# Reordering the step of a software-pipelined adapter, attention and decoder kernel, with one addition moved from ScalarE to VectorE

**Trace summary.** One profiled execution on the slowest core, in us unless ns is written; L12 is line 12 of the kernel. 1 busy time (PEld: TensorE's weight loads), 2 busy tenths in 40 slices (PEclk: granted clock), 3 DMA queues, 4 the chain that ended last, 5 costly groups with the idle time before them and its releaser, 6 DMA issues.

```text
span 379.7 us, 14907 instructions
## 1 busy us (share of the span) xinstructions
PE 356.6 (94%) x5714; PEld 271.1 (71%) x5714; DVE 280.0 (74%) x422; ACT 286.4 (75%) x599; POOL 257.4 (68%) x291
## 2 busy tenths in 40 slices
PE   3999779999999999999999999989999989999875
PEld 3565656777777877767777777777777767787652
DVE  0674879788888778876878888768888876887621
ACT  2735394988888888896888888688889886877852
POOL 6653485877788877775878777777877776742321
PEclk9999678999999999999999999999999999999998
DMA  7649354355455555555556555445555655333311
GB/s 227 249 149 307 124 159 161 99 173 172 160 170 175 181 172 190 190 188 170 166 179 190 182 181 169 138 140 188 190 188 190 183 166 170 105 113 107 121 57 55
DMA packets 44632, 62.60 MB, mean 165 GB/s; under 512 B 6780, under 2 KB 23674, under 8 KB 44314
## 3 DMA queue, kind: packets, MB, share of 16 engines
q10 hardware_dynamic: 13104, 32.85, 25.7%
q1 hardware_dynamic: 31466, 28.86, 24.9%
HBM read 36.41 MB, written 16.89 MB: 140 GB/s over the span
## 4 chain that ended last, share of the span: by engine, by line
PE 83%; issue 4%; DMA 3%; DVE 3%; ACT 2%; ACTq 2%; POOL 1%; SPq 1%; POOLq 0%; DVEq 0%
PE ps_k L403 17%; PE ps_k L447 14%; PE ps L391 13%; PE ps_g L428 8%; PE ps_f L375 8%; PE ps_g L415 8%; PE ps_h L354 7%; PE ps_g L437 4%; DMA bk<-ct 2%; PE ps_g L380 2%; DMA cols<-columns 1%; ACTq L551 1%; PE ps_h L359 1%; PE ps_h L281 1%; POOL wk L774 1%
## 5 line engine op out<-in xcount | busy, mean ns | idle before, releaser
L774 POOL TENSOR_TENSOR wk<-w3s,bc 128x512 f32<-128x512 f32 x28 | 35.6, 1272 | 56.8 <-ACT pa L572 56.8
L403 PE MATMUL ps_k<-wk,x 128*128 128x256 f32 x256 | 67.3, 408 | 3.0 <-POOL x L748 1.9
L447 PE MATMUL ps_k<-su,wo 128*128 128x256 f32 x256 | 64.0, 391 | 1.1 <-ACT wo L609 1.1
L403 PEld LDWEIGHTS ps_k<-wk,x 128*128 128x128 f32 x256 | 48.2, 198 | 19.6 <-issue 13.9
L391 PE MATMUL ps<-x,w 128*128 128x256 f32 x256 | 61.5, 384 | 0.0
L748 POOL TENSOR_TENSOR x<-x,yc 128x512 f32<-128x512 f32 x32 | 41.1, 1284 | 17.8 <-DVE yc L949 17.8
L447 PEld LDWEIGHTS ps_k<-su,wo 128*128 128x128 f32 x256 | 45.9, 189 | 9.3 <-ACT wo L609 1.3
L391 PEld LDWEIGHTS ps<-x,w 128*128 128x128 f32 x256 | 47.4, 194 | 6.0 <-issue 0.5
L415 PE MATMUL ps_g<-bk,km 128*32 128x64 f32 x2048 | 45.0, 222 | 0.9 <-DMA bk<-ct 0.9
L760 POOL TENSOR_TENSOR su<-su,sinv 128x512 f32<-128x512 f32 x32 | 33.6, 1050 | 17.1 <-DVE sinv L990 17.1
L630 ACT ACTIVATE am<-pt,pair 128x512 f32<-128x512 f32 x64 | 42.7, 717 | 0.0
(11 more groups left out here) (111 smaller groups left out, 721.3 us busy)
## 6 DMA issues: line engine op xcount, KB each, us to landing
bc<-rows_dram ACTq DMA_DIRECT2D x28, 448.0 KB, 4.9
bk<-ct SPq DMA_DIRECT2D x128, 64.0 KB
v_dram<-vt SPq DMA_DIRECT2D x32, 256.0 KB, 2.7
bv<-v_dram SPq DMA_DIRECT2D x128, 64.0 KB, 2.5
outT<-su ACTq DMA_DIRECT2D x32, 256.0 KB, 2.1
xin<-xT ACTq DMA_DIRECT2D x28, 256.0 KB, 3.3
su<-wdec ACTq DMA_DIRECT2D x1, 1935.0 KB, 10.5
su<-wdec ACTq DMA_DIRECT2D x1, 1920.0 KB, 8.5
```

Of the source, the lines that this page charges most:

```text
L403: mm = pe.matmul(ps_k[:, a * D:(a + 1) * D], x2[:, slot, c * S + a * P:c * S + (a + 1) * P], wk[:, par, c, :], start=(c == 0), stop=(c == ...
L447: mm = pe.matmul(ps_o[:, o * S:(o + 1) * S], wo[:, par, c, o * P:(o + 1) * P], ot[:, c * S:(c + 1) * S], start=(c == 0), stop=(c == C - 1) ...
L774: pool.tensor_tensor(wk[:, par, :, :], wks[:, :, :], bc[:, par, R_DK:R_DK + D].unsqueeze(1).to_broadcast([P, C, D]), ALU.mult).then_inc(wk ...
```

**Starting point.**

| what | value |
|---|---|
| median of 3 runs (lowest to highest) | 380.76 us (379.41 to 381.69) |
| the profiled execution: its time | 381.52 us |
| its span in the profile | 379.7 us |
| PE busy, of the span | 356.6 us (94%) |
| DVE, ACT, POOL busy | 280.0 (74%), 286.4 (75%), 257.4 us (68%) |
| from 100 to 200 us: PE, DVE, ACT, POOL busy | 98.73, 79.81, 83.73, 76.79 us |
| from 200 to 300 us: PE, DVE, ACT, POOL busy | 98.44, 80.76, 84.32, 77.08 us |
| granted TensorE clock, both stretches | 1.00 of full speed |
| waits of the keys' matmul (L403) for the residual sum x2 of POOL (L748) | 2 in all, 1.9 us |

**Reference program.**

```python
down = relu(x @ w_down); x = x + (down @ w_up + x)        # w_down, w_up: scaled and shifted per batch
x = x + clip((x * styles) @ weight.T * dcoefs + bias, -256, 256)
kx = modulated_linear(x)                                  # viewed as (token, 16 heads, 16)
A = softmax(einsum('bnhd,bnjd->bnhj', kx, kx) / 4)        # heads of one token attend to each other
x = x + modulated_linear(einsum('bnhj,bnjd->bnhd', A, kx))
U = (cond @ W_dec + b_dec).reshape(B, 257, K)
x = x + x @ (U @ V)[:256] + (U @ V)[256]
```

**Patch.** TensorE's step becomes: down projection, scores, up projection, attention, keys, turn, first layer, and the output projection of the same batch i (it stood in step i + 1, after the scores). The addition `r` moves from ScalarE to VectorE. ScalarE's `z` moves ahead of `make_w1` and `exp`. GpSimd makes x2 ahead of the key weights, and x3 ahead of the probabilities. VectorE makes x1 and turns the attended values ahead of the softmax sums, and takes the keys ahead of the output. The last three batches keep an order of their own (`late`).

```diff
@@ -471,6 +471,8 @@
                     variances(ps_t, 2, x2[:, 1, :])
 
             def step(i, j):
+
+                late = i >= B - 3
                 if i == B:
                     out_proj(i - 1, (j + 1) % 2)
                 if i == 2:
@@ -479,20 +481,24 @@
                     down_and_l3_in(i + 4, j % 2, i - 2, j % 2)
                 if has(i + 1):
                     scores(i + 1, (j + 1) % 2)
+                if late and i < B - 1:
+                    out_proj(i - 1, (j + 1) % 2)
+                if late and has(i):
+                    attend(i, j % 2)
                 if i == B - 1:
-                    attend(i, j % 2)
-                if has(i - 1) and i < B:
                     out_proj(i - 1, (j + 1) % 2)
-                if has(i) and i < B - 1:
-                    attend(i, j % 2)
                 if has(i + 4) or has(i - 2):
                     up_and_l3_out(i + 4, i - 2)
+                if not late:
+                    attend(i, j % 2)
                 if has(i + 3):
                     key(i + 3, (j + 3) % UNROLL, (j + 1) % 2)
                 if has(i):
                     turn(i)
                 if has(i + 4):
                     l1(i + 4)
+                if i < B - 4:
+                    out_proj(i, j % 2)
                 if i == 0:
                     after(pe, on_ready, 0)
                     decoder(1)
@@ -649,13 +655,6 @@
                                          scale=pb[:, par, PB_DEMODO + c:PB_DEMODO + c + 1], bias=obs[:, c:c + 1])
                 ins.then_inc(z_ready, 1)
 
-            def r(b, par):
-                after(act, r_done, b)
-                after(act, l3_done, b - 1)
-                if isinstance(b, int) and b == 0:
-                    act.wait_ge(zero_m, 3)
-                act.activation(rr[LOW, :], ps_h[LOW, 0:S], ACT.Identity, bias=pb[LOW, par, PB_ULAST:PB_ULAST + 1]).then_inc(rr_ready, 1)
-
             def loads(b, par):
                 if has(b) and (not isinstance(b, int) or b >= 2):
                     load_x(b, par)
@@ -694,21 +693,21 @@
                 if isinstance(i, int) and i < 0:
                     fill(i, j)
                     return
+                if isinstance(i, int) and i == 1:
+                    first_demodulation()
+                late = isinstance(i, int) and i >= B - 3
                 if isinstance(i, int) and i == B:
                     z(i - 1, (j + 1) % 2)
                 if has(i + 4):
                     put_parameters(i + 4)
-                if has(i + 4):
                     relu(i + 4)
-                if has(i - 2):
-                    r(i - 2, j % 2)
+                if has(i - 1) and not late:
+                    z(i - 1, (j + 1) % 2)
                 if has(i + 4):
                     make_w1(i + 4)
                 if has(i + 1):
                     exp(i + 1)
-                if isinstance(i, int) and i == 1:
-                    first_demodulation()
-                if has(i - 1) and not (isinstance(i, int) and i == B):
+                if late and i < B:
                     z(i - 1, (j + 1) % 2)
                 if has(i + 2):
                     mask_keys(i + 2)
@@ -814,18 +813,18 @@
                 if isinstance(i, int) and i < 0:
                     fill(i, j)
                     return
+                if has(i + 3) and not (isinstance(i, int) and i == 0):
+                    make_x2(i + 3, (j + 3) % UNROLL)
                 if has(i + 4):
                     make_wk(i + 4, j % 2)
-                if has(i + 3) and not (isinstance(i, int) and i == 0):
-                    make_x2(i + 3, (j + 3) % UNROLL)
                 if isinstance(i, int) and i == 1:
                     decoder_bias(1)
                 if has(i + 5):
                     scale_down(i + 5, (j + 1) % 2)
-                if has(i + 1):
-                    probs(i + 1)
                 if has(i - 1):
                     make_x3(i - 1, (j - 1) % UNROLL, (j + 1) % 2)
+                if has(i + 1):
+                    probs(i + 1)
                 if has(i + 5):
                     scale_up(i + 5, (j + 1) % 2)
 
@@ -1001,6 +1000,14 @@
                 dve.transpose(on.rearrange("p (r h d) -> p d r h", r=2, h=H),
                               ps_a.rearrange("p (m c d) -> p d c m", c=NC, d=DH)).then_inc(on_ready, 1)
 
+            def r(b, par):
+                after(dve, r_done, b)
+                after(dve, pb_ready, b)
+                after(dve, l3_done, b - 1)
+                if isinstance(b, int) and b == 0:
+                    dve.wait_ge(zero_m, 3)
+                dve.tensor_scalar(rr[LOW, :], ps_h[LOW, 0:S], pb[LOW, par, PB_ULAST:PB_ULAST + 1], None, ALU.add).then_inc(rr_ready, 1)
+
             def make_out(b, par):
                 after(dve, l3_done, b)
                 after(dve, x3_ready, b)
@@ -1042,22 +1049,25 @@
                 if isinstance(i, int) and i == 1:
                     turn_decoder(1)
                     decoder_last()
+                if has(i - 2):
+                    r(i - 2, j % 2)
                 if has(i + 1):
                     softmax_max(i + 1)
                     softmax_shift(i + 1)
+                if has(i + 4):
+                    make_x1(i + 4, j % 2)
+                if has(i):
+                    turn_attended(i)
                 if has(i + 1):
                     softmax_sum(i + 1)
                     softmax_inverse(i + 1)
-                if has(i):
-                    turn_attended(i)
-                if has(i + 4):
-                    make_x1(i + 4, j % 2)
+                if has(i + 3):
+                    take_keys(i + 3)
                 if has(i - 2):
                     make_out(i - 2, j % 2)
                 if has(i + 1):
                     turn_probs(i + 1)
                 if has(i + 3):
-                    take_keys(i + 3)
                     turn_keys(i + 3, (j + 1) % 2)
                     turn_values(i + 3, (j + 1) % 2)
                 if isinstance(i, int) and i == 0:
```

More of the change, by code:

```diff
@@ L824, in step @@
                     scale_down(i + 5, (j + 1) % 2)
+                if has(i - 1):
+                    make_x3(i - 1, (j - 1) % UNROLL, (j + 1) % 2)
                 if has(i + 1):
                     probs(i + 1)
-                if has(i - 1):
-                    make_x3(i - 1, (j - 1) % UNROLL, (j + 1) % 2)
                 if has(i + 5):
```

**Outcome.** New time over old: 1.089, so slower.

| what | before | after |
|---|---|---|
| median (lowest to highest) | 381.23 us (379.41 to 382.53), 4 runs | 414.89 us (412.82 to 417.59), 4 runs |
| after to before, with 95% interval | | 1.089 (1.080 to 1.098) |
| span of the profiled execution | 379.7 us | 411.0 us |
| PE busy from 100 to 200 us | 98.73 us | 89.35 us |
| starts of y from about 83 us on, 23 steps | 82.96 to 318.78 us: 10.25 us a step | 82.45 to 346.27 us: 11.47 us a step |

The medians are over all executions of a kernel, while the ratios leave out the few that fell into a slower state of the chip. Every ratio in this document is to the kernel before as it ran in the same group: 381.23 us here, 380.30 us beside the first four experiments, 380.83 us beside the last two.

The account below looks back on a forecast made before the run. It took a ring across the engines, about 10.4 us a step, to bound the kernel. Ring 10 us, less 1.9 us of waits and about 1 us at the start, net +7: 388 us, range 378 to 394.

Parts of the forecast that it names:

- a ring of one step would overtake TensorE: Dependences across the engines' orders, from y to the next y: about 10.4 us a step against TensorE's 10.00.
- TensorE would wait at the up projection: On TensorE in the steady steps: it waits there for the relu behind y; no size of its own.
- The price of the ring: Over some 26 steps with the whole ring, 0.4 us lost in each: 10 us.
- the one from the masks' start to y's: Term on ScalarE, from the start of the probabilities' masks to the next y's start: 1.38 us, read in the kernel before.
- The handover from the clip to x2: One of three handovers between engines, estimated at 0.05 us each from the 0.03 us between y and clip.
- x2 first would remove TensorE's 1.9 us of waits for it: On TensorE: the keys' waits for x2, 1.9 us, go because GpSimd makes x2 first.
- the new order could at best take away TensorE's idle time: Strongest other side: GpSimd's tasks run shorter, ring under 10 us, about 4 us saved, 377 us; over 0.5% faster: 0.22.

Follow-up runs that it names:

- the first four experiments: Kernel after with GpSimd's old order, 415.16 us; y before DMA issues, 397.1; r on ScalarE, 411.49; kernel before with GpSimd's new order, 397.0.
- the last two: Kernel after with the probabilities ahead of x3 again on GpSimd, 384.82 us; the same with store and load issues ahead of the masks, 398.81 us.

**Why the direction was right and the size nearly five times too small.**

**That a ring of one step would overtake TensorE: right, and the main cause.** The prediction added up y, clip, x2, key weights, down weights, x3, probabilities, their turn and their masks to 10.4 us against TensorE's 10.0. In the kernel after, undisturbed steps (no long DMA issue, full clock) took 10.48 to 10.70 us ahead of the loop and 10.72 to 10.96 us in it. With GpSimd's new order put alone into the kernel before, a step took 11.00 us on the mean and the kernel 397.0 us. With x3 alone put back behind the probabilities, and all else of the change kept, it took 384.8 us instead of 414.9. So the place of x3 ahead of the probabilities, 1.09 us of work in a ring that had no slack for it, is behind 30 of the 34 us.

**That TensorE would wait at the up projection: right.** It waited there 30.0 us in 25 waits. The profile names r as the releaser. With r back on ScalarE the kernel took 411.5 us, its interval overlapping that of the kernel after: the name in the profile was that of the last link, not of the cause.

**The price of the ring, 26 x 0.4 = 10 us, and so 388 us: the step that failed.** It took the ring to be 0.4 us longer than TensorE's step, and all steps to be alike. On the mean of 23 steps the kernel after lost 1.22 us a step, 28 us in all, and the kernel took 414.9 us. The term of the ring that was too small is the one from the masks' start to y's, 1.38 us in the sum and 1.73 in the loop; a term for long issues and one for TensorE's clock were missing. Against the kernel with x3 put back, the 23 steps took 29.6 us more. Split by what the traces of the two show, which is an estimate, as no run separates the parts, that is:

- about 14 us by the ring proper: 0.6 us a step, 10.72 against 10.08. The 1.38 us were read where the masks had not to be waited for: the store was issued 0.22 us before they started, and the last issue ended before they did. In the ring the masks are waited for, the issues start only 0.14 us after them, and y starts 0.40 us behind the masks. The handover from the clip to x2 took 0.08 us in most steps and 0.22 in some, against the 0.05 of the estimate. The Trainium skill, "DMA: Bandwidth & Descriptors", section "Anatomy of one DMA — SWDGE (gpsimd) path", says that any semaphore wait of a transfer happens on the issuing sequencer before dispatch; the trace with the issues moved ahead of the masks agrees: the masks came 1.05 us late, behind three issues of which the first, a store, had waited for its data.
- 10.7 us by nine DMA issues of loads on ScalarE's queue that took 0.92 to 1.99 us instead of 0.34. The kernel before had two such issues in these steps, 1.67 and 1.99 us, and the steps that hold them took 12.10 and 12.55 us from y to y instead of 10.00. All eleven stood beside an issue on SyncE's queue. Why they are more frequent here stays open: with x3 put back there was none, and with all of GpSimd's order put back there was none either, though the masks were waited for in both.
- about 5 us by six steps with the granted clock at 0.50 for some 3 us, 0.7 to 0.9 us longer each than a step at full clock. All six came after a step with a long issue. In one of them TensorE had idled 1.96 us before the up projection, and the clock fell from 1.00 to 0.50, 2.4 to 1.2 GHz; idle times of 2.67 and 2.82 us ahead of two other up projections were followed by no fall. By the Trainium skill, "TensorE: Matmul & The Clock Gate", section "What's actually happening", there are these two states and nothing between; the 1 us windows of the trace agree, 1.00 and 0.50, with mixtures only where a window holds both. A second chain, up projection, attention, turned attention, softmax sums, probabilities, is only 0.6 to 0.8 us shorter than the ring by GpSimd, so at half the clock it sets the step.

**That x2 first would remove TensorE's 1.9 us of waits for it: right but without weight.** None is left in the kernel after. But x2 has to come first now: with all of GpSimd's order put back, x1 waited for x2 45.7 us in 26 waits, the softmax sums behind it came late, and the kernel took 415.2 us. x1 ahead of the sums closes a ring of 11.4 us of its own if x2 is late; the prediction did not look for rings other than the one.

**That the new order could at best take away TensorE's idle time, about 4 us: not reached.** With x3 put back TensorE idled 3.1 and 2.8 us in the two stretches of 100 us, more than the 1.3 and 1.6 of before: an undisturbed step took 10.08 us, by a second ring through the softmax sums, against 10.00. The kernel still took 1.1% (0.4 to 1.8%) longer than before, but not in the steady steps, 23 of which took 234.2 us against 235.8. What it lost stands behind the start of the last y: 48.8 us to the end against 41.1, at a lower granted clock (windows of the kernel with x3 put back, then of the kernel before: start and end, length, busy time of PE, PEld, DVE, ACT and POOL, granted clock, DMA share, GB/s):

```profile
332.94:381.70 48.76, 36.29 (x555) 25.34 (x554) 23.06 (x36) 20.43 (x42) 9.74 (x9) 0.85 0.23 74
```
```profile
338.62:379.70 41.08, 33.23 (x560) 23.46 (x559) 20.16 (x30) 23.27 (x48) 9.73 (x9) 0.97 0.27 85
```

Which of the remaining moves costs that, the order that the last batches have of their own among them, wasn't tried.

**What to carry to other kernels.**

In a software pipeline with several engines in order, follow the dependences across the orders of all engines until they come back to the same operation one step later, and add up that ring: a task moved into it can cost its whole duration, even on an engine that is busy for 68% of the time, until another ring sets the pace: here 0.64 us of an undisturbed step for a task of 1.09. Look for a second and a third ring before trusting the sum: putting one engine's order back opened another one here. In the sum take the waits and DMA issues as they will be when the engine waits, not as they are in a trace where it comes late anyway, and treat slack as shared: here a step 0.5 to 0.9 us too long grew to 1.2 on the mean by long issues and by TensorE's clock.

**What the runs showed of the hardware.**

The issue of a 448 KB load on ScalarE's queue took 0.34 to 0.41 us in most steps and up to 2.13 us in some (with GpSimd's new order alone), and y, the next operation in ScalarE's order, started only after it. In the kernels before and after each long issue, eleven in the steady steps, overlapped an issue on SyncE's queue. In the loop, short issues on ScalarE's queue start 0.54 to 0.59 us apart. An addition of 30 x 256 from PSUM took 0.48 us on VectorE and 0.47 us on ScalarE. The operations of GpSimd kept their durations in every order (x2 1267 to 1284 ns, x3 1089 to 1092 ns on the mean), beside a VectorE that was 69 to 84% busy.
